# Norms, transposes and first queries of a four-layer block by tiles or pairs of tiles, and the key-spreading transfers in four parts

**Trace summary.** How to read it: one execution, slowest core, us unless ns; L and a number is a source line. 1 busy time by engine, 2 the same in 40 slices (tenths; PEclk the granted TensorE clock), 3 DMA queues, 4 the chain that set the end, 5 groups by cost and what they waited for, 6 DMA issues and landing times.

```text
span 1160.1 us, 46277 instructions
## 1 busy us (share of the span) xinstructions
PE 1051.0 (91%) x20606; PEld 723.8 (62%) x20606; DVE 718.8 (62%) x1829; ACT 629.1 (54%) x836; POOL 223.0 (19%) x180
## 2 busy tenths in 40 slices
PE   6799999659988999999997799999989899999898
PEld 1477777436754666666674456666646467778577
DVE  7878876363157777773323677787477678787212
ACT  3477668323325766668231467776701367777442
POOL 4612111020012121102001623432000221210000
PEclk9899999968998999999998899999999999999999
DMA  5524435700221567777321256677420213331011
GB/s 173 168 74 102 110 81 124 172 1 19 89 79 35 138 154 170 166 168 172 93 89 73 57 108 168 144 169 173 122 56 1 82 37 103 84 96 44 2 55 45
DMA packets 45747, 115.96 MB, mean 100 GB/s; under 512 B 11039, under 2 KB 15100, under 8 KB 45420
## 3 DMA queue, kind: packets, MB, share of 16 engines
q1 hardware_dynamic: 45548, 112.99, 38.4%
HBM read 46.58 MB, written 0.23 MB: 40 GB/s over the span
## 4 chain that ended last, share of the span: by engine, by line
PE 71%; DVE 11%; issue 10%; ACT 4%; POOL 3%; DMA 1%; POOLq 0%; SPq 0%; ACTq 0%; DVEq 0%
PE ps L726 33%; PE ps L883 11%; PE ps L997 7%; PE ps L981 7%; PE ps L866 7%; DVE mx_part L1423 3%; DVE klo L1402 1%; PE ps L844 1%; DVE masked_scores L1419 1%; PE ps L718 1%; PE ps L952 1%; ACT probs L1112 1%; DVE big L1353 1%; ACT big L1164 1%; POOL rstd L609 1%
## 5 line engine op out<-in xcount | busy, mean ns | idle before, releaser
L1112 ACT ACTIVATE probs<-ps 125x896 f32<-125x896 f32 x384 | 349.5, 918 | 193.8 <-PE ps L866 102.8
L726 PE MATMUL ps<-khi,qn 128*32 128x500 f16 (+1 forms) x2880 | 280.9, 380 | 24.4 <-DVE mx_part L1423 6.9
L1419 DVE CUSTOM_DVE_ANT_0 masked_scores<-ps,mask_q 112x500 bf16<-112x500 f32 x384 | 244.0, 673 | 91.8 <-PE ps L726 86.6
L883 PE MATMUL ps<-probs,v_aug 125*18 125x112 f32 x6144 | 281.1, 260 | 4.2 <-issue 3.5
L1423 DVE TENSOR_REDUCE mx_part<-ps 128x1 f32<-128x500 f32 x336 | 210.5, 670 | 70.2 <-PE ps L726 69.9
L883 PEld LDWEIGHTS ps<-probs,v_aug 125*18 125x18 f32 x6144 | 172.3, 98 | 94.2 <-issue 61.0
L726 PEld LDWEIGHTS ps<-khi,qn 128*32 128x32 f16 (+1 forms) x2880 | 82.5, 94 | 64.8 <-issue 18.3
L726 PE MATMUL ps<-qb,kq 97*32 97x224 f16 x3072 | 116.5, 261 | 4.6 <-issue 4.5
L866 PEld LDWEIGHTS ps<-qb,kq 125*128 125x128 f16 x1536 | 79.9, 98 | 56.1 <-issue 44.9
L866 PE MATMUL ps<-qb,kq 125*128 125x112 f16 x1536 | 110.3, 215 | 1.5 <-ACT qb L1104 1.5
L726 PE MATMUL ps<-ctxT,kvw 128*32 128x500 f32 (+1 forms) x776 | 103.0, 608 | 9.0 <-DMA xb<-in_xb 9.0
(11 more groups left out here) (242 smaller groups left out, 1056.6 us busy)
## 6 DMA issues: line engine op xcount, KB each, us to landing
ctxT<-in_ctxT SPq DMA_DIRECT2D x32, 750.0 KB, 6.8
kq<-khi SPq DMA_DIRECT2D x128, 187.5 KB, 4.1
weights<-in_moe SPq DMA_DIRECT2D x24, 512.0 KB, 3.6
kq<-khi SPq DMA_DIRECT2D x128, 93.8 KB, 2.5
kq<-klo SPq DMA_DIRECT2D x64, 187.5 KB, 4.1
kq<-mask_q SPq DMA_DIRECT2D x32, 328.1 KB
kq<-klo SPq DMA_DIRECT2D x64, 93.8 KB, 2.5
xw<-in_xw SPq DMA_DIRECT2D x4, 448.0 KB, 4.3
```

What stands on the lines that cost most here:

```text
L726: last = mm(out_[m:m + n], weights_[:, m:m + n], moving, start=start, stop=stop)
L883: last = mm(ps[32 * j:32 * j + VW, BANK_PV, r * T:(r + 1) * T], v_aug[0:KK, g % 2, kt, t8, :], probs[0:KK, n % N_PROBS, t8 * T:(t8 + 1) * ...
L1112: A(probs[0:KK, n % N_PROBS, :].rearrange("p (a c) -> p a c", a=2), ps[0:KK, 2 * k:2 * k + 2, 0:448], ACT.Exp).then_inc(exp_done, 1)
L1419: V.tensor_tensor_reduce(out=masked_scores[:, i % 2, :], in0=ps[0:w, bk, 0:KP], in1=mask_q[:, g % 2, k * KP:(k + 1) * KP], scale=1.0, scal ...
```

**Starting point.**

| what | value |
|---|---|
| time, median of 3 | 1158.38 us |
| profiled execution: its own time, its span | 1161.87 us, 1160.1 us |
| mean granted TensorE clock | 0.969 of full speed |
| TensorE busy (products) | 1051.0 us, 91% |
| VectorE, ScalarE, GpSimd busy | 718.8, 629.1, 223.0 us |
| chain that ended last: TensorE, VectorE, issue, ScalarE, GpSimd | 71%, 11%, 10%, 4%, 3% |

**Reference program.**

```python
x = x + L0_xattn(layernorm(x), ctx, ctx)             # 16 heads
x = x + L0_ffn(layernorm(x))                         # h = t + self_attention(ln1(t)); h + moe_gelu(ln2(h)), top 2 of 8
x = x + L1_xattn(layernorm(x), ctx, ctx, mask)
x = x + L1_ffn(layernorm(x))                         # moe_relu, top 2 of 8
x = x + L2_xattn(layernorm(x), ctx, ctx, tri, padding)
x = x + L2_ffn(layernorm(x))                         # gated attention over 16 experts
x = x + L3_xattn(layernorm(x), ctx, ctx)
x = x + L3_ffn(layernorm(x))                         # moe_silu, top 2 of 8
# layernorm: (x - mean) / sqrt(var + 1e-5) over 128 features
```

**Change tried.** Statistics are aggregated tile by tile, the variance and the reciprocal root are made for two tiles at a time, and the norms of a pair wait for their own root. The four transposes go into two banks, a pair each, with one copy for each pair. Where queries follow (`Q_TURNS`), the first sequence's query product (56 columns) is made between the two pairs, from the first half of `yT`, and its queries are scaled and expanded before the remaining ones are scaled. The idle products around the transposes go from 12 to 7 and from 3 to 2. In the key spreading, the second to fourth quads wait for two, four and six score slots of the group that runs, unless that group is the first of its layer.

```diff
--- before.py
+++ after.py
@@ -175,6 +175,7 @@
 W_TURN = 2
 AFFINE = (1, 2)
 OWN_STATS = (0, 2)
+Q_TURNS = (0, 3, 5, 7)
 
 
 def tiles(step):
@@ -184,23 +185,24 @@
 
 def with_stats(step):
 
-    steps = [step + "0"]
-    for t in range(1, NT):
-        steps += [f"{step}{t}", f"stats{t - 1}"]
-    return steps + [f"stats{NT - 1}"]
+    steps = [f"{step}0", f"{step}1", "stats0"]
+    for t in range(2, NT):
+        steps += [f"{step}{t}", f"stats{t - 1}", f"aggr{t - 2}"]
+    return steps + [f"stats{NT - 1}", "var0", f"aggr{NT - 2}", f"aggr{NT - 1}", "var1"]
 
 
 def phase_steps(phase):
 
     kind, n = phase
     if kind == "ln":
-        return {"dve": tiles("stats") * (n in OWN_STATS) + ["aggr", "var"] + tiles("norm"), "pool": ["rstd"]}
+        return {"dve": ["stats0", "aggr0", "stats1", "aggr1", "var0", "stats2", "aggr2", "stats3", "aggr3", "var1"] * (n in OWN_STATS) + tiles("norm"),
+                "pool": ["rstd0", "rstd1"]}
     if kind == "turn":
-        return {"pe": ["turned"], "act": ["copied"]}
+        return {"pe": ["turned0"] + ["qn0"] * (n in Q_TURNS) + ["turned1"], "act": ["copied0", "copied"]}
     if kind == "q":
         return {"pe": ["qn", "q"], "act": ["scaled", "hi0", "hi_lo0", "hi1", "hi_lo1"],
                 "pool": ["kept0"] * (n == 2) + ["lo0"] + ["kept1"] * (n == 2) + ["lo1"],
-                "dve": ["sbias"] + ["qnf"] * (n == 2) + ["q16", "with_bo"]}
+                "dve": ["sbias"] + (["qnf0"] * (n == 2) + ["first"]) + ["qnf"] * (n == 2) + ["q16", "with_bo"]}
     if kind == "out":
         return {"dve": with_stats("added"), "pe": tiles("projected")}
     if kind == "moe":
@@ -343,6 +345,7 @@
         mv = sb("mv", [T, NT, 2], F32)
         ve = sb("ve", [T, NT], F32)
         rstd = sb("rstd", [T, NT], F32)
+        TURN_BANKS = (0, 3)
         mhalf = sb("mhalf", [P, NT * 8], F32)
         sm = sb("sm", [T, 16, NT * E2], F32)
         s1 = sb("s1", [T, 12, NT], F32)
@@ -505,6 +508,8 @@
                     sp.wait_ge(scores_done, KT * (g - 1))
                 masked = g // B in MASKED
                 for quad in range(QUADS):
+                    if g >= 2 and quad and (g - 1) % B:
+                        sp.wait_ge(scores_done, KT * (g - 1) + 2 * quad)
                     r = slice(32 * quad, 32 * quad + 32)
                     for blk, part in enumerate((khi[r, g % 2, :], klo[r, g % 2, :], khi[r, g % 2, :])):
                         dst = kq[32 * blk:32 * blk + 32, g % 2, :, quad, 0:KV]
@@ -604,9 +609,12 @@
                     nc.gpsimd.memset(*fills[n]).then_inc(pool_ready, 1)
 
             def rsqrt(ph):
-                after(pool, "dve", ph, "var")
+                made = ph if ph[1] in OWN_STATS else prior_of(ph)
                 pool.wait_ge(pool_ready, 3 if ph == ("ln", 0) else N_FILLS)
-                nc.gpsimd.tensor_tensor(rstd[:, :], ve[:, :], mhalf[0:T, 0:NT], ALU.pow).then_inc(pool_step, 1)
+                for part in range(2):
+                    after(pool, "dve", made, f"var{part}")
+                    nc.gpsimd.tensor_tensor(rstd[:, 2 * part:2 * part + 2], ve[:, 2 * part:2 * part + 2],
+                                            mhalf[0:T, 0:2], ALU.pow).then_inc(pool_step, 1)
 
             def normalize(g):
 
@@ -637,7 +645,7 @@
                 if kind == "ln":
                     rsqrt(ph)
                     if n == 0:
-                        after(pool, "pool", ph, "rstd")
+                        after(pool, "pool", ph, "rstd1")
                         fill(range(3, N_FILLS))
                 elif kind == "sim":
                     after(pool, "dve", ph, "sim2_max")
@@ -926,13 +934,18 @@
                 if kind == "turn":
                     src, before = src_of_turn[n]
                     if n:
-                        keep_busy(12, IDLE_BANK[n])
+                        keep_busy(7, IDLE_BANK[n])
                     for t in range(NT):
                         after(pe, "dve", before, f"norm{t}")
-                        last = nc.tensor.transpose(ps[:, 0, t * T:(t + 1) * T], src[:, t, :], ident[0:T, 0:T])
-                    last.then_inc(pe_step, 1)
+                        last = nc.tensor.transpose(ps[:, TURN_BANKS[t // 2], (t % 2) * T:(t % 2 + 1) * T], src[:, t, :], ident[0:T, 0:T])
+                        if t % 2:
+                            last.then_inc(pe_step, 1)
+                            if t == 1 and n in Q_TURNS:
+                                pe.wait_ge(xw_in, 16 * (Q_TURNS.index(n) + 1))
+                                after(pe, "act", ph, "copied0")
+                                mm(ps[:, 2, 0:S], xw[:, 0:D], yT[:, 0:S], start=True, stop=True).then_inc(pe_step, 1)
                     if n:
-                        keep_busy(3, 3)
+                        keep_busy(2, 1)
                 elif kind == "sim":
                     after(pe, "dve", ph, "sim2")
                     mm(ps[:, 6, 0:E2], ones_f[:, :], sim2[:, 0, :], start=True, stop=True).then_inc(pe_step, 1)
@@ -1147,13 +1160,15 @@
             for ph in program_order():
                 kind, n = ph
                 if kind == "turn":
-                    after(act, "pe", ph, "turned")
-                    if n in AFFINE:
-                        act.wait_ge(const_in, 16 * N_CONST)
-                        k = 2 + 2 * AFFINE.index(n)
-                        A(yT[:, :], ps[:, 0, 0:TOK], ACT.Identity, bias=fb[:, k + 1:k + 2], scale=fb[:, k:k + 1]).then_inc(act_step, 1)
-                    else:
-                        A(yT[:, :], ps[:, 0, 0:TOK], ACT.Copy).then_inc(act_step, 1)
+                    for part, step in enumerate(("turned0", "turned1")):
+                        after(act, "pe", ph, step)
+                        half, of = yT[:, 2 * part * T:2 * (part + 1) * T], ps[:, TURN_BANKS[part], 0:2 * T]
+                        if n in AFFINE:
+                            act.wait_ge(const_in, 16 * N_CONST)
+                            k = 2 + 2 * AFFINE.index(n)
+                            A(half, of, ACT.Identity, bias=fb[:, k + 1:k + 2], scale=fb[:, k:k + 1]).then_inc(act_step, 1)
+                        else:
+                            A(half, of, ACT.Copy).then_inc(act_step, 1)
                 elif kind == "q":
                     if n == 0:
                         for item in FIRST_ITEMS[KS:]:
@@ -1376,6 +1391,11 @@
                        sm[:, 15, t * E2:(t + 1) * E2].unsqueeze(2).broadcast_to([T, E2, HD2]), ALU.mult).then_inc(dve_step, 1)
                 add_and_take_stats(ph, "f", "added")
 
+            def variances(ph, part):
+
+                after(dve, "dve", ph, f"aggr{2 * part + 1}")
+                TS(ve[:, 2 * part:2 * part + 2], mv[:, 2 * part:2 * part + 2, 1], 1e-5, None, ALU.add).then_inc(dve_step, 1)
+
             def add_and_take_stats(ph, made, added, banks=TILE_BANKS, weight=None, take=True, base=x, total=x):
 
                 for t in range(NT):
@@ -1388,9 +1408,17 @@
                     if t and take:
                         after(dve, "dve", ph, f"{added}{t - 1}")
                         V.bn_stats(st[:, t - 1, :], total[:, t - 1, :]).then_inc(dve_step, 1)
+                    if t >= 2 and take:
+                        after(dve, "dve", ph, f"stats{t - 2}")
+                        V.bn_aggr(mv[:, t - 2, :], st[:, t - 2, :]).then_inc(dve_step, 1)
                 after(dve, "dve", ph, f"{added}{NT - 1}")
                 if take:
                     V.bn_stats(st[:, NT - 1, :], total[:, NT - 1, :]).then_inc(dve_step, 1)
+                    variances(ph, 0)
+                    for t in (NT - 2, NT - 1):
+                        after(dve, "dve", ph, f"stats{t}")
+                        V.bn_aggr(mv[:, t, :], st[:, t, :]).then_inc(dve_step, 1)
+                    variances(ph, 1)
 
             def side(item):
                 kind, g, i = item
@@ -1597,17 +1625,15 @@
                     src, dst = ln_io(n)
                     if n in OWN_STATS:
                         for t in range(NT):
+                            if n:
+                                after(dve, "dve", prior_of(ph), f"norm{t}")
                             V.bn_stats(st[:, t, :], src[:, t, :]).then_inc(dve_step, 1)
-                        after(dve, "dve", ph, f"stats{NT - 1}")
-                    else:
-                        after(dve, "dve", prior_of(ph), f"stats{NT - 1}")
+                            after(dve, "dve", ph, f"stats{t}")
+                            V.bn_aggr(mv[:, t, :], st[:, t, :]).then_inc(dve_step, 1)
+                            if t % 2:
+                                variances(ph, t // 2)
                     for t in range(NT):
-                        last = V.bn_aggr(mv[:, t, :], st[:, t, :])
-                    last.then_inc(dve_step, 1)
-                    after(dve, "dve", ph, "aggr")
-                    TS(ve[:, :], mv[:, :, 1], 1e-5, None, ALU.add).then_inc(dve_step, 1)
-                    after(dve, "pool", ph, "rstd")
-                    for t in range(NT):
```

(25 more changed lines are left out.)

**Predicted.** Attention keeps TensorE busy and unchanged; one chain bounds nine passages. Five at 0.7 us (3.5), three at 1.7, 0.8 and 0.4 sum to about 10 us, giving 1149.0 us, range 1143.5 to 1155.0.

**After the run.** Change in run time: -0.64%.

The changed kernel took 1147.73 us (median of 10 runs, 1142.22 to 1151.69) against 1154.6 us for the kernel before in the same sessions (10 runs, 1150.8 to 1159.97). The ratio is 0.9936, 95% interval 0.9914 to 0.9958: about 7.4 us faster. The profiled execution has a span of 1146.3 us, 13.8 us less than the one shown of before. About half of that is chance: that execution of before took 1161.87 us, 7.3 us over the median of its kernel.

A forecast was written before the change was run, and what follows sets the result against it.

The forecast's parts named there:

- A root for a pair takes 0.7 us: GpSimd's reciprocal root in the passages: about 0.16 us a column, so 0.7 us for a pair.
- the first starts 0.4 us sooner: First root of a passage: can start about 0.4 us sooner, since it needs two tiles only.
- the last norm ends 0.5 us sooner: Passage of the last layer: two roots in a row end near 904.7, the last norm about 0.5 us earlier.
- the copy takes 0.33: Copy behind the transposes: falls from 0.54 us to about 0.33 for the half that counts.
- 0.7 us for each of five passages without queries: Passages from a residual sum to the next products, without queries: 0.7 us saved in each of five, 3.5 us together.
- The first queries alone end the wait of 1.2 us in front of the scores: In front of attention: first 56 columns multiplied alone, expanded queries ready near 907.1, against 1.24 us of waiting before.
- the last layer's scores start near 908.2: Last layer's passage: TensorE itself is the limit, at about 908.2, where the first scores started at 909.89.
- 1.7 us each for three layers: Passages in front of attention: 1.7 us saved in each of three layers, the first layer counted apart.
- 0.8 us in the first layer: In front of the first layer's attention: perhaps 0.8 us saved, as its inputs are still landing.
- 0.4 us more where two norms follow each other: Layer 0, where two norms come in a row: a gain of 0.4 us.
- The four-part transfers bring nothing: Key transfers: should land ahead of their reader, may shorten TensorE's 5.4 us of issue waits; nothing taken for it.
- The strongest way to the other side: Passages: TensorE falls to its lower clock, each loses 2 us or more, late key transfers add; about 1164 us.

**Why the prediction was right, and what it left out.**

The forecast was 9.4 us faster (1158.38 to 1149.0, range 1143.5 to 1155.0); measured were 7.4 us, and 1147.73 us lies inside the range. That the two times lie so close is partly luck: in these sessions the kernel before took 1154.6 us, 3.8 us less than the time that the forecast started from. **The main cause of the gain is the shorter chain in the passages between a residual sum and the next products, that is the roots, norms, transposes and copies by pairs. The change also cuts the idle products, and TensorE then runs the query products in front of the attention of layers 1 to 3 at its lower clock, which takes a part of the gain back.** Without the first queries, so with the pairs and the four-part transfers left, the kernel took 1143.85 us, ratio 0.9926 (0.9898 to 0.9954), and the four-part transfers alone gave 0.9996. The cut of the idle products alone, in the kernel before, stands clear on the other side: ratio 1.0056 (1.0029 to 1.0082), 6.4 us slower. The changed kernel with 12 and 3 idle products took 1141.74 us, ratio 0.9916 (0.9887 to 0.9945); the times alone do not separate this from the change's 0.9936 (0.9914 to 0.9958).

- *A root for a pair takes 0.7 us, the first starts 0.4 us sooner, the last norm ends 0.5 us sooner, the copy takes 0.33; 0.7 us for each of five passages without queries.* Right: 0.702 us, 0.42, 0.57 and 0.36 us. In the trace the root starts 0.67 us behind the last residual sum where it was 1.09, in every passage except the first of the kernel and the second of the two norms that follow each other in layer 0, and root to last norm shrinks from 2.16 to 2.01 us. With the half copy that makes 0.75 us a passage. No run changes root, norms and copies one by one; their shares are read from the trace.
- *The first queries alone end the wait of 1.2 us in front of the scores; TensorE itself is then the limit, and the last layer's scores start near 908.2 on the timeline of before, where they stood at 909.89; 1.7 us each for three layers.* Half right, and 2.1 us came of the 5.1. The expansion of the first queries did start 1.86 us closer to the last norm, and TensorE was the limit. But 908.2 is 2.9 us behind the forecast's last norm, which supposes products of the length of before (at that length it measured 3.05), and this step failed in layers 1 and 3. The first two products took 0.95 to 1.09 us there, the scores started 4.41 and 4.44 us behind the last norm where it had been 4.08, and from the residual sum to the scores only 0.24 and 0.20 us were won. With 12 and 3 idle products the products took 0.54 to 0.61 us and the scores started at 3.05, 1.03 us closer than before; with the 0.57 us of the norms this is 1.6 us of the 1.7 forecast. At the lower clock the step is worth nothing: with all queries in one product the scores came at 4.35 and 4.36 us. In layer 2 the forecast's 1.7 us came out (from the residual sum to the first scores 12.64 us before and 10.94 after), but by luck: there the idle products hold the transposes, and the cut alone, in the kernel before, brings 0.94 us of it.
- *0.8 us in the first layer, and 0.4 us more where two norms follow each other.* The first is not borne out: with the step, the two-part product puts 0.8 us in front of the key products that the first scores of that layer wait behind. The second is about half right: that passage gained 0.9 us, with 0.7 + 0.4 forecast, of which 0.75 is what the other passages gained too.
- *The four-part transfers bring nothing.* Right as far as the times show: alone they gave a ratio of 0.9996 (0.9977 to 1.0015), though a transfer landed in 3.3 us for 4.1.
- *The strongest way to the other side: five fewer idle products lower the clock.* It happened, but did not outweigh the chain. In the profiled execution the granted clock was 0.76 in the passage into layer 1. The mean granted clock of the runs fell from 0.971 to 0.9675 and came back to 0.971 with the idle products. The forecast named this cost and put none of it into the sum.

The Trainium skill (TensorE: Matmul & The Clock Gate, What's actually happening) says that the throttled state is the default and that activity releases it. These traces agree: products that nobody reads, 12 for 7, held the passages into layers 1 and 3 at 1.00.

What stays open: how much of the 6.4 us of the cut alone is paid in the changed kernel. By the ratios it is 0.9936 - 0.9916 = 0.2%, 2.3 us, with intervals of two to three times that. The shorter chain leaves TensorE a shorter pause (0.87 us, against 1.59 us with the cut on the old chain), so it should be less; that is argued, not shown. Open too is the size of the chain's gain. By the trace it is about 6 us (eight passages at 0.75); with the pairs, all queries in one product and 12 and 3 idle products the kernel took 1143.3 us, a ratio of 0.9911 (0.9880 to 0.9943), which is 10.3 us (6.6 to 13.8). The difference is not attributed.

**What to carry to other kernels.**

When a wait is shortened, products that only fill it should be cut by what the wait lost and no more: read the pause that is left in front of the next real product, and the length of the products behind it. Read it passage by passage: where the real work is ready before the filling ends, as in front of layer 2, the filling itself is the wait (4.46 us behind the last norm with 12 products, 2.73 with 7). No run set the number for each passage. A step that splits a product to feed another engine sooner pays only if TensorE, in program order, can reach the consumer sooner too; where other work stands in between, as in layer 0, the split puts its own time in front (0.8 us). Before a difference of two traces is explained, set each profiled execution beside the median of its kernel: here half of the 13.8 us was one long execution.

**What the runs showed of the hardware.**

- The granted clock fell behind short pauses. In the changed kernel TensorE paused 0.87 us in front of the transposes and 0.54 us for the first copy in the passage into layer 1, and the next products of 448 columns ran at 0.95 us for 0.54, the lower of its two levels (1.2 and 2.4 GHz). With pauses of 0 and 0.54 us they did not, nor in the kernel before with 0.65 and 0.16 us.
- In the four traces with 12 and 3 idle products the first two query products of layers 1 to 3 kept the full clock (0.54 to 0.62 us) in all 12 passages; in the four with 7 and 2, one or both of them were longer than that in 10 of 12.
- The passage alone does not settle whether the clock falls: with the change, but the transfers in one row, layer 1 kept 0.54 us and layer 3 had 0.95 with the same passages.
- GpSimd's power has a fixed part: 0.70 us for 2 columns, 1.01 for 4 and 2.91 for 16; by these three it is an estimated 0.38 us and 0.16 us a column. Two halves cost 0.4 us more than the whole, and still helped, since the second overlaps the norms of the first pair.
